# Turning each group's probabilities in two parts, with scores or a projection unit between them

### What does this kernel compute?

```python
def _attention(x, wq, wk, wv, wo, cos, sin, causal_bias):   # 16 heads of 64, 4 key heads
    ...                                                     # q, k projected and rotated, v projected
    scores = jnp.einsum('bhqd,bhkd->bhqk', q, k) / jnp.sqrt(jnp.asarray(HD, x.dtype))
    scores = scores + causal_bias
    attn = jax.nn.softmax(scores, axis=-1)
    out = jnp.einsum('bhqk,bhkd->bhqd', attn, v)
    ...
    return out @ wo
def _moe(x, wr, wg, wu, wd):                                # 8 experts, the best 2 of each row
    ...
for l in range(L):                                          # L = 4
    x = jnp.clip(x + _attention(_rms(x, ln1_w[l]), ...), -100.0, 100.0)
    x = jnp.clip(x + _moe(_rms(x, ln2_w[l]), ...), -100.0, 100.0)
```

### What was edited?

Turning the probabilities and weighing the values become two functions. The first two banks of a group are turned, then comes the second half of a group's scores (heads 2 and 3) or one unit of the projection of queries and keys (there are five), and then the third bank and the weighted sums. One half-step (`place(it, 4)`) stands before the third projection unit now and not behind it. VectorE masks the first group of an iteration in two halves, with the reciprocal of an earlier group and a half-step of the experts between them. No instruction is added or left out, and the slots of the rings stay as they were.

```diff
--- before.py
+++ after.py
@@ -809,7 +809,7 @@
                 mm.then_inc(sem("yt_mm"), 1)
 
 
-            def scores(it, q):
+            def scores(it, q, pairs=(0, 2)):
                 par = it % 2
                 pe.wait_ge(sem("rope_done"), 5 * it + 2 + q)
 
@@ -824,7 +824,7 @@
                                     QKT[par][r, 2 + 2 * q + i // 2, rows * P:(rows + 1) * P],
                                     QKT[par][r, q // 2, 0:keys], start=True, stop=True)
 
-                for i in (0, 2):
+                for i in pairs:
                     bank_is_free(i)
                     product(i, 0, P)
                     bank_is_free(i + 1)
@@ -838,10 +838,10 @@
             def u_is_free(key):
                 at_least(pe, "u_free", U_AT[key] - U_RING + 1)
 
-            def attend(it, q):
+            def turn_probs(it, q, parts):
 
                 pe.wait_ge(sem("probs_ready"), 4 * it + q + 1)
-                for i in range(3):
+                for i in parts:
                     key = ("probs", it, q, i)
                     t_is_free(key)
                     for j in range(4):
@@ -849,6 +849,9 @@
                         mm = T.transpose(psum[:, t_bank(key), j * P:(j + 1) * P],
                                          probs[:, q, head, tile * P:(tile + 1) * P], ident)
                     mm.then_inc(sem("t_full"), 1)
+
+            def weigh_values(it, q):
+
                 u_is_free(("o", it, q))
                 weigh(it, q, 0)
                 weigh(it, q, 2).then_inc(sem("u_full"), 1)
@@ -1023,15 +1026,25 @@
             for it in range(-1, NIT + 1):
                 now, coming, old = 0 <= it < NIT, it + 1 < NIT, it >= 1
                 if now:
-                    scores(it, 0)
+                    scores(it, 0, (0,))
                 place(it, 0)
                 if old:
-                    attend(it - 1, 2)
+                    turn_probs(it - 1, 2, (0, 1))
+                if now:
+                    scores(it, 0, (2,))
+                if old:
+                    turn_probs(it - 1, 2, (2,))
+                    weigh_values(it - 1, 2)
                 place(it, 1)
                 if now:
-                    scores(it, 1)
-                if old:
-                    attend(it - 1, 3)
+                    scores(it, 1, (0,))
+                if old:
+                    turn_probs(it - 1, 3, (0, 1))
+                if now:
+                    scores(it, 1, (2,))
+                if old:
+                    turn_probs(it - 1, 3, (2,))
+                    weigh_values(it - 1, 3)
                 if now:
                     project_v(it)
                 place(it, 2)
@@ -1048,11 +1061,14 @@
                     turn_routed(it - 1)
                 if 0 <= it - LATE_FROM < (B - LATE) // 2:
                     turn_late(it - LATE_FROM)
+                place(it, 4)
+                if now:
+                    turn_probs(it, 0, (0, 1))
                 if coming:
                     project_qk(it + 1, range(2, N_QK1))
-                place(it, 4)
-                if now:
-                    attend(it, 0)
+                if now:
+                    turn_probs(it, 0, (2,))
+                    weigh_values(it, 0)
                 if old:
                     route_logits(it - 1)
                 place(it, 5)
@@ -1060,9 +1076,14 @@
                     scores(it, 3)
                 place(it, 6)
                 if coming:
-                    project_qk(it + 1, range(N_QK1, N_QK))
-                if now:
-                    attend(it, 1)
+                    project_qk(it + 1, range(N_QK1, N_QK - 1))
+                if now:
+                    turn_probs(it, 1, (0, 1))
+                if coming:
+                    project_qk(it + 1, range(N_QK - 1, N_QK))
+                if now:
+                    turn_probs(it, 1, (2,))
+                    weigh_values(it, 1)
                 if old:
                     route_ranks(it - 1)
                 place(it, 7)
@@ -1717,8 +1738,8 @@
                 t_was_read(dve, ("h", it))
                 V.tensor_tensor(h_lo, hT, h_hi.bitcast(F32), ALU.subtract).then_inc(sem("h_lo_ready"), 1)
 
-            def mask_and_max(it, q):
-                for i in range(4):
+            def mask_and_max(it, q, heads=range(4)):
+                for i in heads:
                     key = ("head", it, q, i)
                     s_is_full(dve, key)
                     V.tensor_tensor_reduce(probs[:, q, i, 0:P], psum[:, s_bank(key), 0:P], mask[:, P:2 * P],
@@ -1864,10 +1885,12 @@
             for it in range(-1, NIT + 1):
                 now, coming, old = 0 <= it < NIT, it + 1 < NIT, it >= 1
                 if now:
-                    mask_and_max(it, 0)
+                    mask_and_max(it, 0, range(2))
                 if old:
                     invert(it - 1, 3)
                 place(it, 0)
+                if now:
+                    mask_and_max(it, 0, range(2, 4))
                 if old:
                     copy_o(it - 1, 2)
                 if it + 2 < B:
```

### What did one profiled run look like?

One profiled execution on the slowest core, in us unless ns is written; L12 is line 12 of the kernel. 1 busy time (PEld: TensorE's weight loads), 2 busy tenths in 40 slices (PEclk: granted clock), 3 DMA queues, 4 the chain that ended last, 5 costly groups with the idle time before them and its releaser, 6 DMA issues.

```text
span 3133.1 us, 66182 instructions
## 1 busy us (share of the span) xinstructions
PE 2585.6 (83%) x20342; PEld 2090.3 (67%) x20342; DVE 2275.7 (73%) x8455; ACT 1955.4 (62%) x6799; POOL 1871.2 (60%) x1701
## 2 busy tenths in 40 slices
PE   2277777999789988999889988999889988999772
PEld 2266656777677766777667767777677766777662
DVE  8887777886677777777777777767777777777553
ACT  2066666767667766767667666777566666676520
POOL 1156666555667676666766666666656666666333
PEclk6589998999899999999999999999899999999875
DMA  9522223764465535554566524553454524553584
GB/s 355 224 78 75 72 80 130 233 218 165 169 198 190 199 115 188 197 188 138 182 202 203 181 100 153 177 172 119 136 175 162 172 84 154 176 172 104 200 269 120
DMA packets 295869, 518.78 MB, mean 166 GB/s; under 512 B 40736, under 2 KB 166224, under 8 KB 295136
## 3 DMA queue, kind: packets, MB, share of 16 engines
q1 hardware_dynamic: 279136, 480.97, 45.3%
q0 software_dynamic: 16384, 33.59, 3.5%
HBM read 323.79 MB, written 106.73 MB: 137 GB/s over the span
## 4 chain that ended last, share of the span: by engine, by line
PE 51%; DVE 16%; ACT 15%; POOL 8%; issue 5%; SPq 2%; DMA 2%; POOLq 0%; DVEq 0%; ACTq 0%
PE psum L867 8%; ACT arena L1126 8%; PE psum L849 7%; PE psum L823 4%; PE psum L926 4%; ACT arena L1135 4%; PE psum L869 3%; PE psum L976 3%; PE psum L906 3%; POOL rows_in L1382 2%; PE psum L908 2%; PE psum L907 2%; PE psum L977 2%; PE psum L978 2%; POOL arena L1391 2%
## 5 line engine op out<-in xcount | busy, mean ns | idle before, releaser
L1126 ACT ACTIVATE arena<-arena 128x128 f32<-128x128 f32 (+1 forms) x2048 | 902.4, 446 | 63.4 <-DVE arena L1726 63.4
L1391 POOL TENSOR_TENSOR arena<-arena 128x512 f32<-128x512 f32 (+1 forms) x512 | 745.4, 1476 | 153.5 <-DVE arena L1732 153.4
L1406 POOL TENSOR_TENSOR arena<-arena 128x512 f32<-128x512 f32 x320 | 402.2, 1283 | 584.3 <-DMA arena<-arena 584.2
L1135 ACT COPY arena<-psum 128x512 f32<-128x512 f32 x768 | 425.4, 588 | 311.8 <-PE psum L849 311.1
L849 PE MATMUL psum<-arena 128*128 128x128 f32 x3072 | 449.6, 284 | 167.6 <-ACT arena L1135 154.5
L849 PEld LDWEIGHTS psum<-arena 128*128 128x128 f32 x3072 | 345.1, 144 | 257.7 <-ACT arena L1135 214.8
L823 PE MATMUL psum<-arena 64*128 64x128 f32 (+1 forms) x4096 | 431.4, 346 | 52.0 <-DVE arena L1726 35.6
L1726 DVE CUSTOM_DVE_ANT_0 arena<-psum,arena 128x256 f32<-128x256 f32 x1024 | 430.0, 420 | 0.0
L1705 DVE TENSOR_TENSOR arena<-psum,arena 128x512 f32<-128x512 f32 x640 | 393.7, 680 | 10.3 <-PE psum L908 9.9
L1736 DVE COPY arena<-psum 128x512 f32<-128x512 f32 x256 | 176.4, 689 | 307.8 <-PE psum L869 304.4
L1126 ACT ACTIVATION_READ_ACCUMULATOR arena<-arena 128x1 f32 x2048 | 390.8, 191 | 0.0
(11 more groups left out here) (209 smaller groups left out, 5517.6 us busy)
## 6 DMA issues: line engine op xcount, KB each, us to landing
gu<-gu_kept SPq DMA_DIRECT2D x320, 512.0 KB, 4.3
wd<-wd_kept SPq DMA_DIRECT2D x320, 256.0 KB, 4.1
arena<-arena SPq DMA_DIRECT2D x128, 384.0 KB, 3.1
arena<-arena SPq DMA_DIRECT2D x128, 256.0 KB
arena<-rows_in SPq DMA_DIRECT2D x320, 64.0 KB
rows_out<-arena SPq DMA_DIRECT2D x320, 64.0 KB, 2.6
rows_in<-arena SPq DMA_DIRECT2D x34, 512.0 KB, 7.1
rows_out<-arena SPq DMA_DIRECT2D x34, 512.0 KB, 13.0
```

The source lines that it names most:

```text
L1126: ins = A.activation(a, a, ACT.Exp, bias=negmax[:, q, k:k + 1], scale=-1.0, accum_out=rowsum[:, q, k:k + 1])
L1135: A.copy(turned[:, 4 * P * i:4 * P * (i + 1)], psum[:, t_bank(key), :]).then_inc(sem("t_free"), 1)
L1391: ins = G.tensor_tensor(a, a, r[:, :, t:t + 1].broadcast_to([P, 4, P * (t + 1)]), ALU.mult)
L1406: G.tensor_tensor(keys_and_queries(it, u), keys_and_queries(it, u), turned_part[:, u, :], ALU.add) \
```

### What were the times without the change?

| | before |
|---|---|
| time, median of 3 runs (lowest, highest) | 3130.55 us (3118.86, 3137.51) |
| span of the profiled execution | 3133.1 us |
| TensorE matmul (PE) busy | 2585.6 us (83%) |
| TensorE weight load (PEld) busy, beside it | 2090.3 us (67%) |
| VectorE (DVE) busy | 2275.7 us (73%) |
| ScalarE (ACT) busy | 1955.4 us (62%) |
| GpSimd (POOL) busy | 1871.2 us (60%) |
| chain that ended last | PE 51%, DVE 16%, ACT 15%, POOL 8%, issue 5% |

### What happened to the run time?

Change in run time: -1.3%.

| | before | after |
|---|---|---|
| time, median (runs) | 3127.07 us (4) | 3087.94 us (4) |
| ratio of times, 95% interval | 1 | 0.9874 [0.9841, 0.9906] |
| span of the profiled execution | 3133.1 us | 3097.3 us |
| TensorE matmul busy | 2585.6 us (83%) | 2578.2 us (83%) |
| chain that ended last: PE, POOL, DVE, ACT | 51%, 8%, 16%, 15% | 42%, 17%, 17%, 11% |

The kernel became 39 us faster, where 60 us had been forecast. All times and ratios are of fast runs; one run further down fell into a slower state of the chip (3194.15 us at a granted clock of 0.82) and is left out. In the changed file L849 still turns the probabilities and L823 still makes the scores; L1156 copies the turned banks, L1412 normalises (L1391 before), L870 and L872 weigh the values, L909 to L911 project, and L1147 takes the exponentials.

What follows compares the result with a forecast made beforehand. TensorE was taken to bound the kernel where the change acts. Three groups gave 71 us at most (46 us by idle alone), the fourth nothing, about 60 us saved in sum: 3070 us predicted, range 3015 to 3125 us.

Steps and rivals of the forecast that it cites:

- three groups at 0.37 us in all of 64 iterations: Third bank's wait in three of an iteration's four groups: covering it saves 71 us at most; about 60 us forecast in sum.
- the idle time that the trace names: Before the third bank of an ordinary group: 0.24 us named idle, giving 46 us saved by the idle alone.
- a half of the scores at half of their time: Scores moved between second and third bank: two heads, half of 1.58 us, so 0.79 us, cover the wait.
- The wait was on the path that sets the end: Third bank's wait for ScalarE's copy of the first: claimed to lie on the chain of waits, running bank, copy, bank.
- The long wait at the start of an iteration: Fourth group's third bank waits 1.90 us behind 3.51 us of ScalarE exponentials; moving the scores there saves nothing.
- The way to the other side: Second scores behind eight transposes: masking and exponentials 0.9 us later, 58 us lost, 3188 us; slower by over 0.5%: chance 0.09.

### Why the gain was real, and two thirds of what was forecast

**The main cause of the gain.** For each group of four heads TensorE turns three banks of probabilities into a ring of two, and the third must wait until ScalarE has copied the first. Other matmuls in front of the third bank cover that wait: in the three groups of an iteration that wait only shortly (called q0, q1 and q3), 181 waits of 45.6 us became two of 0.7 us. The gain that is shown is that of the group that has a projection unit to put there at the end of an iteration (q1): parted alone, it brought 0.66% of time (ratio 0.9934, [0.9912, 0.9956]), half of the whole change (0.9874), and with q1 alone left in one piece the other half stayed (ratio 0.9941, [0.9918, 0.9964]). Where that other half comes from is not shown. How q1 gains can be read from the timelines of TensorE in one iteration, before and after (start us, us, engine, line, operation, and in brackets the idle time with its releaser):

```profile
1100.43 1.04 PE L849 MATMUL psum<-arena 128*128 128x128 f32 x8
1101.71 0.66 PE L849 MATMUL psum<-arena 128*128 128x128 f32 x4 [0.24 <-ACT arena L1135]
1102.30 0.65 PE L867 MATMUL psum<-arena 128*64 128x256 f32 x4
```

```profile
1096.69 1.04 PE L849 MATMUL psum<-arena 128*128 128x128 f32 x8
1097.48 0.37 PE L909 MATMUL psum<-h_hi,wqk_hi 128*128 128x256 f32 x1
...
1098.27 0.60 PE L849 MATMUL psum<-arena 128*128 128x128 f32 x4
1098.80 0.65 PE L870 MATMUL psum<-arena 128*64 128x256 f32 x4
```

Before, the third bank begins 1.28 us after the first. After, the six matmuls of the unit begin 0.79 us after it, and the third bank 0.79 us after them. The transposes of these banks start 0.11 us apart, so two banks need 0.87 us, and 0.41 us of the 1.28 were waiting, more than the 0.24 us that the trace names as idle, since the ends of the matmuls are modelled. The stretch from the logits to the ranks became 0.45 us shorter in the median, and 22.3 us in the sum of 46 iterations.

**The step that failed: three groups at 0.37 us in all of 64 iterations.** The forecast read one ordinary group and multiplied it by three groups and 64 iterations, 71 us, of which it kept about 60. The wait itself was sized well: 0.41 us against 0.37 us, and of the idle time that the trace names 45 us went, where the forecast had 46. But a wait that is covered was counted as time that is saved. Measured in the median were 0.45 us in one group, and 0.10 and 0.09 us in the other two. Summed over the 46 iterations behind the first twelve, without two in which a batch of experts starts late before, q1 saved 22.3 us, while q3 lost 5.9 and q0 lost 3.4: 13.0 us, where three groups at 0.37 us would give 51.

*Where scores cover the wait (q3), parting them costs most of what it covers.* TensorE's timeline at this place, before and after:

```profile
1071.52 1.58 PE L823 MATMUL psum<-arena 64*128 64x128 f32 x16
1073.03 1.09 PE L849 MATMUL psum<-arena 128*128 128x128 f32 x8
1074.36 0.66 PE L849 MATMUL psum<-arena 128*128 128x128 f32 x4 [0.24 <-ACT arena L1135]
```

```profile
1068.95 0.93 PE L823 MATMUL psum<-arena 64*128 64x128 f32 x8
1069.81 1.09 PE L849 MATMUL psum<-arena 128*128 128x128 f32 x8
1070.83 0.93 PE L823 MATMUL psum<-arena 64*128 64x128 f32 x8
1071.68 0.66 PE L849 MATMUL psum<-arena 128*128 128x128 f32 x4
```

By starts, the sixteen score matmuls take 1.51 us in one piece and 0.86 + 0.85 = 1.71 us in two, 0.20 us more. The eight transposes take 1.02 us between two pieces of scores, against 0.79 us between two projection units, so of the 1.33 us to the third bank before only 0.31 us are won. What is left is 0.11 us: from the scores to the third bank it was 2.84 us and is 2.73 us. Summed over the kernel, the busy time of the scores rose from 431.4 to 469.8 us. The forecast had taken a half of the scores at half of their time. The Trainium skill, TensorEngine Tiling (Array Packing), section "Key Properties", says that changing the tiling mode drains the engine; the trace agrees in that the two extra passages between the 64-row scores and the 128-row transposes go with the 0.20 us. In the sum even the 0.11 us were lost, as TensorE waits longer for GpSimd in front of this group's first bank: 18.0 us in 48 iterations, against 8.3 us before. With this group alone parted the waits for normalised probabilities rose from 12.8 to 41.1 us in the whole kernel, and the ratio was 0.9996 [0.9982, 1.0009].

*Where the moved unit had covered another wait (q0), that wait came out.* The third projection unit used to stand between the turning of the routed rows and the first bank, and ScalarE copied the routed tile meanwhile. Now it stands behind the second bank, and the second bank waits for that copy (L1200). TensorE's timeline after:

```profile
1085.47 0.60 PE L849 MATMUL psum<-arena 128*128 128x128 f32 x4
1086.29 0.66 PE L849 MATMUL psum<-arena 128*128 128x128 f32 x4 [0.22 <-ACT arena L1200]
1086.70 0.36 PE L909 MATMUL psum<-h_hi,wqk_hi 128*128 128x256 f32 x1
...
1087.49 0.60 PE L849 MATMUL psum<-arena 128*128 128x128 f32 x4
```

The second bank begins 0.82 us after the first here, and 0.73 us in the median of the 48 iterations, in each of them 0.05 us after the end of that copy; 0.44 us would do without a wait (four transposes, 0.11 us apart). With the unit behind the first bank instead, the weighted sums waited 0.33 us for a copy, and the stretch became only 0.04 us shorter. Why the sum of this stretch rose by 3.4 us is not shown. With this group in one piece the kernel kept nearly all of the gain (ratio 0.9867, [0.9841, 0.9892]).

*In the first twelve iterations, in which TensorE has little expert work, nothing was gained (523.5 and 524.0 us).* TensorE reached the turning earlier and waited for GpSimd there. Its waits in these twelve iterations, before (two rows) and after (two rows):

```profile
PE psum L849 <- ACT arena L1135: 25.2, 46, 1.9
...
PE psum L849 <- POOL arena L1391: 2.2, 1, 2.2
```

```profile
PE psum L849 <- POOL arena L1412: 27.4, 16, 2.6
...
PE psum L849 <- ACT arena L1156: 0.5, 2, 0.4
```

24.7 us of waiting for the copy went, and 25.2 us of waiting for normalised probabilities came. With 120 us of normalising left out in the whole kernel the same twelve iterations took 509.6 us before the change and 505.7 us after it, so GpSimd sets a part of their pace in both. Later in the kernel GpSimd is near as well: the chain of waits after the change runs through it in an iteration in which it passed along TensorE before (start us, us, what):

```profile
1073.39 0.96 POOL rows_in L1403
...
1075.42 2.88 POOL arena L1412 x2
...
1082.38 0.94 POOL arena L1377
...
1084.76 0.39 ACT arena L1195
1085.14 0.72 ACT w_hi L1223
1085.87 0.38 ACT arena L1200
1086.29 0.66 PE psum L849 x4
```

Scatter, normalising, gather and root run one behind the other on GpSimd, ScalarE scales the routed rows, rounds a piece of the weights (L1223) and copies the turned rows, and the second bank of q0 stands at the end. With the 120 us of normalising left out the changed kernel took 41 us less, the kernel before 31 us less. So GpSimd sets a part of the pace in both; that it does so more after the change is what the chain suggests (8% to 17% of the span), but the difference of 10 us is within the intervals.

**What was right.** The wait was on the path that sets the end, and covering it made the kernel faster, within the stated range. That it came out so near is in part luck: 25 of the 38 us that the 48 iterations of the two profiles differ by lie where the forecast counted nothing, 12.9 us in two late starts of a batch of experts and 12.2 us at the start of the other iterations. The long wait at the start of an iteration was rightly counted as nothing by its own stretch: ScalarE's exponentials stand in front of the copy that ends it, the pair of scores only changed sides, and the stretch went from 6.59 to 6.65 us. The 12.2 us may come from the granted clock, which fell behind that wait in 26 of the 48 iterations, against 34 before; at about 1.4 us each (16.8 against 15.4 us) that is an estimated 11 us. That the change brings this is not shown, as with this group alone parted the clock fell in 35.

**The way to the other side** did not come about: the second pair of scores stood behind eight transposes, but ScalarE's exponentials of that group come behind its copies anyway, and in the 48 iterations the median stretch of this group (q2) became longer by 0.06 us, where this way had 0.9 us.

**What stays open.** With the group at the start of an iteration (q2) and VectorE's halved masking alone the kernel took 8 us less (ratio 0.9973, [0.9954, 0.9992]), which its own stretch does not show. Of the profiles' difference 12.9 us lie in two late starts of a batch of experts, which came out shorter with q2 alone, with q3 alone and with the three groups without q1 as well, and a single profile of each kernel does not tell how often they are late. So the half of the gain that is not q1's stays without a shown cause.

### What carries over to other kernels?

Before independent work is moved into a wait, look at what that work covers where it stands now, and at what is next in line behind the wait: here one place had a second copy to wait for, and twelve iterations had another engine with no slack. Price the moved work as it runs in pieces, by starts in the timeline and not by a share of the whole, above all when it uses the array in another shape than its new neighbours. A wait that is the same in every group is not worth the same in every group: read each one, and count only the iterations in which the waiting engine sets the pace. When the result is read, sum a stretch over the iterations beside taking its median: here two medians fell while their sums rose.

### What did the runs show of the hardware that was not expected?

Eight 128x128 transposes took 0.79 us to the start of the next row between 128-row projections and 1.02 us between 64-row scores, and sixteen score matmuls cost 0.20 us more in two pieces than in one. After the 1.90 us wait before the third bank of q2 the granted clock of TensorE fell in many iterations, though not in all: for the iteration of the earlier trace rows the windows view of the kernel before (us, then busy time and instructions of PE, PEld, DVE, ACT and POOL, the granted clock, DMA share, GB/s) has

```profile
1630.40:1633.90 3.50, 1.60 (x15) 1.20 (x14) 3.10 (x17) 3.33 (x12) 1.04 (x1) 1.00 0.89 336
1633.90:1638.50 4.60, 4.60 (x24) 3.21 (x24) 2.44 (x3) 4.10 (x17) 4.44 (x5) 0.63 0.44 127
```

At 0.63 most of the second stretch ran at 1.2 GHz and not at 2.4 GHz. Ordinary iterations with such a stretch took about 16.8 us from the ranks to the projection of v, those without 15.4 us; the granted clock fell between this bank and the projection of v in 34 of the 48 iterations of the kernel before, in 26 after, in 35 with q2 alone parted and in 27 with q3 alone parted. The last of these took as long as the kernel before (ratio 0.9996), so the counts do not follow the time.
